# The dt projection of a Mamba-style layer in four column tiles, with an f32 matmul that adds the parts

## The edit

The dt weights are laid out as 16 blocks of 128x32, with the 8 heads in the first 8 columns and zeros behind them. Block k writes the 32 PSUM rows from `k % 4 * 32`, so that each column tile sums four blocks. ScalarE copies the bank to `rN`, which grows from 72 to 128 rows, and a new step `dc` multiplies it by a constant f32 matrix `sum4` that adds the four parts and writes the heads three times. c1 reads that product. The steps c1, c2 and c3 each move behind a block of b.

```diff
-    out += [("dt", m), ("c1", m), ("b", m, 0)] + gate[0]
+    out += [("dt", m), ("b", m, 0), ("dc", m), ("c1", m)] + gate[0]
...
-    out += [("c2", m), ("b", m, 1)] + gate[1]
-    out += [("c3", m), ("b", m, 2), ("es", m, 0), ("es", m, 1)] + sq[0:2] + gate[2]
+    out += [("b", m, 1), ("c2", m)] + gate[1]
+    out += [("b", m, 2), ("c3", m), ("es", m, 0), ("es", m, 1)] + sq[0:2] + gate[2]
...
     if kind == "dt":
+        return "dte", a[0] + 1
+    if kind == "dc":
         return "dtr", a[0] + 1
...
-        wdt = ST("wdt", [128, KI * RW], BF16)
+        wdt = ST("wdt", [128, KI * 32], BF16)
...
-        rN = ST("rN", [RW, CH], F32)
+        rN = ST("rN", [128, CH], F32)
...
+        sum4 = ST("sum4c", [128, RW], F32)
...
# TensorE
                     for k in range(KI):
-                        mm = e.matmul(pb[0:RW, :], wdt[:, k * RW:(k + 1) * RW],
+                        p0 = k % 4 * 32
+                        mm = e.matmul(pb[p0:p0 + 32, :], wdt[:, k * 32:(k + 1) * 32],
                                       xc[m % 2][:, k * CH:(k + 1) * CH],
-                                      start=(k == 0), stop=(k == KI - 1))
+                                      start=(k < 4), stop=(k >= KI - 4))
                     mm.then_inc(sem["big"], 1)
+                elif kind == "dc":
+                    m = s[1]
+                    e.wait_ge(sem["dte"], m + 1)
+                    e.matmul(bigbank(s)[0:RW, :], sum4[:], rN[:], start=True, stop=True
+                             ).then_inc(sem["big"], 1)
...
# ScalarE
+                elif kind == "dt":
+                    m = s[1]
+                    e.wait_ge(sem["big"], NBIG[s] + 1)
+                    if m > 0:
+                        e.wait_ge(sem["pc"], NSMALL[("ct", m - 1)] + 1)
+                        e.wait_ge(sem["es"], m)
+                    e.activation(out=rN[:], in_=bigbank(s)[:], func=AF.Copy
+                                 ).then_inc(sem["dte"], 1)
...
# VectorE
-                    pb = bigbank(("dt", m))
-                    e.wait_ge(sem["big"], NBIG[("dt", m)] + 1)
+                    pb = bigbank(("dc", m))
+                    e.wait_ge(sem["big"], NBIG[("dc", m)] + 1)
...
# constants
+    sum4 = np.zeros((128, RW), np.float32)
+    for c in range(4):
+        for r in (0, 32, 64):
+            for h in range(HEADS):
+                sum4[c * 32 + h, r + h] = 1.0
...
+def _dt_cols(w):
+
+    out = np.zeros((128, KI, 32), np.float32)
+    out[:, :, 0:HEADS] = w.reshape(HEADS, KI, 128).transpose(2, 1, 0)
+    return out.reshape(128, KI * 32)
```

More of the change, by code:

```diff
@@ L226 @@
 STEPS += last_steps()
-BIG = [s for s in STEPS if s[0] in ("x", "z", "dt", "b", "c", "f", "o", "g")]
+BIG = [s for s in STEPS if s[0] in ("x", "z", "dt", "dc", "b", "c", "f", "o", "g")]
 SMALL = [s for s in STEPS if s[0] in ("Bt", "G", "D", "Y", "E", "es", "ct", "gn")]
@@ L282, in build_program @@
     dWbc = nc.dram_tensor("Wbc", [8 * 128, INNER], F32, kind="ExternalInput").ap()
-    dWdt = nc.dram_tensor("Wdt", [128, KI * RW], F32, kind="ExternalInput").ap()
+    dWdt = nc.dram_tensor("Wdt", [128, KI * 32], F32, kind="ExternalInput").ap()
     dbdt = nc.dram_tensor("b_dt", [RW, 1], F32, kind="ExternalInput").ap()
@@ L295, in build_program @@
     dselg = nc.dram_tensor("selg", [RW, 4 * 128], BF16, kind="ExternalInput").ap()
+    dsum4 = nc.dram_tensor("sum4", [128, RW], F32, kind="ExternalInput").ap()
     dhalf = nc.dram_tensor("half", [128, 2], F32, kind="ExternalInput").ap()
@@ L416, in ysl @@
             return t[:, off + c0:off + c0 + n]
-        NLOADS = 13
+        NLOADS = 14
         def sp_prog(e):
@@ L424, in sp_prog @@
                              (bdt, dbdt), (acol, dloga), (dcol, ddpar), (gnw, dgnw),
-                             (gnb, dgnb), (half, dhalf)):
+                             (gnb, dgnb), (half, dhalf), (sum4, dsum4)):
                 e.dma_start(out=out[:], in_=in_).then_inc(sem["cload"], 16)
@@ L763, in pe_prog @@
                     for su in range(NSUB):
-                        e.matmul(pb[:, su * 40:(su + 1) * 40], rN[:, su * SUB:(su + 1) * SUB],
+                        e.matmul(pb[:, su * 40:(su + 1) * 40], rN[0:RW, su * SUB:(su + 1) * SUB],
                                  identf[:], start=True, stop=True)
@@ L1144, in dve_prog @@
                         e.wait_ge(sem["es"], m)
-                    e.tensor_scalar(out=rN[:], in0=rB[:], scalar1=acol[:], scalar2=None,
+                    e.tensor_scalar(out=rN[0:RW, :], in0=rB[:], scalar1=acol[:], scalar2=None,
                                     op0=ALU.mult).then_inc(sem["dta"], 1)
@@ L1151, in dve_prog @@
                         sl = slice(su * SUB, (su + 1) * SUB)
-                        e.tensor_tensor_scan(out=rS[:, sl], data0=onesr[:], data1=rN[:, sl],
+                        e.tensor_tensor_scan(out=rS[:, sl], data0=onesr[:], data1=rN[0:RW, sl],
                                              initial=0.0, op0=ALU.mult, op1=ALU.add
@@ L1158, in dve_prog @@
                     e.wait_ge(sem["ss"], NSUB * (m + 1))
-                    e.tensor_sub(out=rN[:], in0=rA[:], in1=rS[:]).then_inc(sem["nx0"], 1)
+                    e.tensor_sub(out=rN[0:RW, :], in0=rA[:], in1=rS[:]).then_inc(sem["nx0"], 1)
                     e.wait_ge(sem["nx0"], m + 1)
@@ L1352, in _consts @@
     half = (np.arange(128)[:, None] // 64 == np.arange(2)[None, :]).astype(np.float32)
-    return dict(ident=ident, identf=identf, negr=negr, sel=sel, selg=selg, half=half)
+    sum4 = np.zeros((128, RW), np.float32)
[3 more added lines that the diff above has]
+                sum4[c * 32 + h, r + h] = 1.0
+    return dict(ident=ident, identf=identf, negr=negr, sel=sel, selg=selg, half=half,
+                sum4=sum4)
+def _dt_cols(w):
+    out = np.zeros((128, KI, 32), np.float32)
+    out[:, :, 0:HEADS] = w.reshape(HEADS, KI, 128).transpose(2, 1, 0)
+    return out.reshape(128, KI * 32)
 def _rows(a):
@@ L1391 @@
             wbc.reshape(8, 128, KI, 128).transpose(0, 3, 2, 1).reshape(8 * 128, INNER)),
-        Wdt=np.ascontiguousarray(
-            _rows(L0_attn_Wdt).reshape(RW, KI, 128).transpose(2, 1, 0).reshape(128, KI * RW)),
+        Wdt=_dt_cols(L0_attn_Wdt),
         b_dt=_rows(L0_attn_b_dt.reshape(HEADS, 1)),
```

## What the kernel has to compute

```python
x = x + 0.5 * ffn(layernorm(x), weight)          # weight 1024 x 1024, sign
u = layernorm(x)
xs = silu(causal_conv(u @ Wx.T)); z = u @ Wz.T    # 2048 channels
b = xs @ Wb.T; c = xs @ Wc.T                      # 8 heads x 64 states each
dt = softplus(xs @ Wdt.T + b_dt)                  # 8 heads: 8 x 2048 weights
# scan: state = exp(dt * a) * state + dt * b * xs ;  y = c . state
out = groupnorm(y + d * xs) * silu(z)
x = x + out @ Wout.T
x = x + 0.5 * ffn(layernorm(x), weight)
```

## The kernel as it stood

| | |
|---|---|
| median of 3 runs | 3041.33 us (2898.2 to 3278.53) |
| the profiled execution | 2901.59 us |
| its span, slowest of 8 cores | 2900.0 us (2877.4 to 2900.0) |
| granted TensorE clock, by core | 0.973 to 0.978 |
| busy: TensorE, its weight loads | 2644.0 us (91%), 1325.9 us (46%) |
| busy: VectorE, ScalarE, GpSimd | 69%, 47%, 16% |
| chain of work that ended last | TensorE 84%, DMA 7%, VectorE 4%, issue 3% |

### Its profile

The page is one execution under the profiler, slowest core; times in us unless marked ns, Lnnn a source line. Parts: engine busy times, 40 slices in busy tenths (PEclk is TensorE's granted clock), DMA queues, the critical chain, the costliest instruction groups (busy, mean ns, idle before and its releaser), DMA issues.

```text
span 2900.0 us, 51150 instructions; the slowest of 8 cores (2877.4 to 2900.0 us)
## 1 busy us (share of the span) xinstructions
PE 2644.0 (91%) x14728; PEld 1325.9 (46%) x14728; DVE 1990.2 (69%) x3475; ACT 1376.1 (47%) x2622; POOL 457.8 (16%) x975
## 2 busy tenths in 40 slices
PE   0669999999999999999999999999887899999998
PEld 0224545545454554545454554545444444444443
DVE  1446777877778686777777777777655767666764
ACT  1235564655656465555556465565553233323330
POOL 2001212212121221212112121221211000000000
PEclk9979999999999999999999999999988999999999
DMA  9575455455535546544545735544766576677653
GB/s 154 99 122 144 120 131 146 113 149 140 138 117 138 150 110 147 137 119 135 117 119 136 163 117 144 139 128 133 179 151 191 158 225 184 190 215 222 183 150 113
DMA packets 447220, 425.37 MB, mean 147 GB/s; under 512 B 346140, under 2 KB 378980, under 8 KB 437092
## 3 DMA queue, kind: packets, MB, share of 16 engines
q1 hardware_dynamic: 412708, 251.93, 33.9%
q0 software_dynamic: 34240, 170.18, 22.8%
HBM read 224.68 MB, written 155.19 MB: 131 GB/s over the span
## 4 chain that ended last, share of the span: by engine, by line
PE 84%; DMA 7%; DVE 4%; issue 3%; ACT 1%; SPq 1%; DVEq 0%; ACTq 0%; POOLq 0%
PE pb L700 28%; PE pb L740 15%; PE pb L754 15%; PE pb L725 13%; PE pb L825 3%; DMA sp_z<-zst 2%; PE pb L829 2%; PE pb L711 2%; PE pb L843 2%; DMA uF<-ut 2%; DMA halfc<-half 1%; DMA xtm<-ut 1%; DVE acc L1120 1%; PE pb L785 1%; PE pb L781 1%
## 5 line engine op out<-in xcount | busy, mean ns | idle before, releaser
L1120 DVE SCALAR_TENSOR_TENSOR acc<-xp,cwc,acc 128x512 f32<-128x512 bf16 x768 | 571.9, 751 | 180.3 <-ACT acc L911 114.4
L700 PE MATMUL pb<-uF,wz 128*128 128x512 bf16 x2048 | 486.3, 381 | 28.2 <-ACT zst L931 28.2
L700 PE MATMUL pb<-uF,wx 128*128 128x512 bf16 x2048 | 485.9, 385 | 17.9 <-DMA uF<-ut 17.9
L725 PE MATMUL pb<-xc,wr 128*128 128x512 bf16 x2048 | 455.6, 382 | 5.2 <-DMA wr<-sp_wbc 5.2
L740 PE MATMUL pb<-wf,xtm 128*128 128x512 bf16 x1024 | 242.6, 381 | 91.5 <-DMA xtm<-ut 91.5
L700 PEld LDWEIGHTS pb<-uF,wx 128*128 128x128 bf16 x2048 | 202.7, 99 | 268.1 <-issue 33.9
L700 PEld LDWEIGHTS pb<-uF,wz 128*128 128x128 bf16 x2048 | 198.4, 98 | 258.2 <-issue 34.4
L725 PEld LDWEIGHTS pb<-xc,wr 128*128 128x128 bf16 x2048 | 200.6, 98 | 247.5 <-issue 14.3
L740 PE MATMUL pb<-wf,uF 128*128 128x512 bf16 x1024 | 227.1, 383 | 5.2 <-DMA uF<-ut 5.2
L754 PE MATMUL pb<-wz,xc 128*128 128x512 bf16 x1024 | 224.9, 382 | 5.6 <-DVE xc L1303 5.6
L754 PE MATMUL pb<-wz,wx 128*128 128x512 bf16 x1024 | 226.0, 382 | 2.1 <-DVE wx L1303 2.1
(11 more groups left out here) (139 smaller groups left out, 3265.4 us busy)
## 6 DMA issues: line engine op xcount, KB each, us to landing
wr<-sp_wbc POOLq DMA_DIRECT2D x125, 512.0 KB, 4.9
sp_xc<-xc SPq DMA_DIRECT2D x64, 512.0 KB, 3.1
sp_z<-zst SPq DMA_DIRECT2D x128, 256.0 KB, 2.7
sp_y<-xc SPq DMA_DIRECT2D x64, 512.0 KB, 4.7
xb<-x POOLq DMA_DIRECT2D x16, 1024.0 KB, 10.4
sp_x<-xb SPq DMA_DIRECT2D x16, 1024.0 KB, 4.4
wx<-sp_y POOLq DMA_DIRECT2D x8, 2048.0 KB, 11.9
wx<-sp_z POOLq DMA_DIRECT2D x8, 2048.0 KB, 10.5
```

The costliest lines, as they stand in the source:

```text
L700: mm = e.matmul(pb[:], w_[:, lo:lo + 128], uF[:, k * CH:(k + 1) * CH], start=(k == 0), stop=(k == KD - 1))
L725: mm = e.matmul(pb[:], wr[:, lo + k * 128:lo + (k + 1) * 128], xc[m % 2][:, k * CH:(k + 1) * CH], start=(k == 0), stop=(k == KI - 1))
L1120: e.scalar_tensor_tensor(out=acc[ot % 2][:], in0=xp[:, lo + k:lo + k + CH], scalar=cw[:, ot * 4 + k:ot * 4 + k + 1], in1=acc[ot % 2][:], o ...
```

## Expected

The prediction took TensorE, busy 91% of the span, as the bound. Per chunk 3.6 - 1.4 - 1.0 = 1.2 us, less 0.1, times 16 chunks saved 18 us off 2898: 2880 us, between 2858 and 2925.

## Measured

The kernel now needs 1.8% more time.

| | before | after |
|---|---|---|
| all runs, median | 2980.72 us (2898.2 to 3278.53) | 2998.28 us (2953.89 to 3286.7) |
| ratio, undisturbed runs | | 1.0181, 95% interval 1.014 to 1.0222 |
| the profiled execution, its span | 2901.59, 2900.0 us | 2953.89, 2951.1 us |
| granted TensorE clock, by core | 0.973 to 0.978 | 0.963 to 0.968 |
| TensorE busy | 2644.0 us (91%) | 2623.7 us (89%) |

The medians hold executions in which a die ran at a lower clock; the ratio leaves them out, and the undisturbed runs after took 2953.9 to 2965.4 us. The kernel became 1.8% slower, some 50 us, although TensorE has less to do.

A forecast was written before the change was run, and what follows sets the result against it.

The forecast's parts named there:

- The four tiles take 1.4 us instead of 3.62.: TensorE, dt projection of each chunk: its 16 matmuls in column tiles would fall from 3.62 to 1.4 us.
- The f32 matmul takes 1.0 us.: TensorE, added once per chunk: one f32 matmul of 512 columns, with load and slower passes, would cost 1.0 us.
- The 0.1 us for switching tile shapes: TensorE, each chunk: 0.1 us taken off the net saving of 1.2 us for switching tile shapes.
- The copy of 0.6 us moves c1 1.5 us later.: ScalarE copy of 0.6 us and c1 one b block later: VectorE would start c1 some 1.5 us later.
- c2 stood behind the normalized rows, so most of the delay is absorbed.: VectorE: c2 at 1096.14 already stood behind rows at 1095.68 waiting for a transfer, absorbing most of c1's 1.5 us delay.
- 0.6 us of slack is left of 1.8.: Scan's last row ends at 1103.60; TensorE, wanting it at 1105.4, would arrive near 1104.2, leaving 0.6 us of 1.8.
- The way to slower: TensorE, dt: four column tiles run one after the other, f32 matmul and switches on top, 1.1 us x 16, about 2916 us.

## Looking back

### Why the prediction was wrong

The forecast was 2880 us, 18 less than before, with 2858 to 2925 as its range. The kernel went the other way, to 1.0181 of the time before (1.014 to 1.0222), with single runs of 2954 to 2965 us.

The main cause: TensorE, done earlier with dt, waited 58.5 us for the decays in es, 3.9 us on average in each of 15 chunks, where it had waited 0.5 us in all. c2, the step that makes them, stood in VectorE's order behind two normalized rows of the next chunk that wait for transposes, and these became late because the next weight load now ran beside them. Behind these waits TensorE's granted clock fell. With the two rows and their transposes moved behind c3, and nothing else changed, the wait fell to 6.7 us and the time to 2892 to 2904 us. With the load alone held back, the wait fell to 19.8 us and the time to 2926 to 2944 us.

Point by point:

- "The four tiles take 1.4 us instead of 3.62." Right in kind and too careful in size: 1.05 us, 16.8 us in all, 3.4 times as fast. By the Trainium skill (TensorE: Matmul & The Clock Gate, "Measured speedup vs the span model") three column tiles had a measured speedup of 2.38; the four here did better for their number, 3.4.
- "The f32 matmul takes 1.0 us." Right: 1.02 us, 16.3 in all. The 0.1 us for switching tile shapes had no row behind it, and no idle time shows there where the records are complete: the next b block started 0.98 us after the first dt matmul.
- "The copy of 0.6 us moves c1 1.5 us later." Right: 0.59 us, and c1 went from 4.02 to 5.57 us after dt.
- "c2 stood behind the normalized rows, so most of the delay is absorbed." This is the step that failed. The delay of c1 itself did little: with the rows out of the way c2 ran 8.77 us after dt, earlier than the 9.35 of before. But the prediction took the rows as fixed at their old times. They hang on transfers, and what TensorE finishes early starts another transfer: the 512 KB weight load moved from 3.8 to 1.45 us behind the first transpose, the fourth row from 8.4 to 9.6 us after dt to 11.2 to 13.1, and c2 from 9.35 to 12.50 (means). With the load held back until the third row was written, c2 was at 9.71 again.
- "0.6 us of slack is left of 1.8." The slack was taken at the last reader of the decays, ct. The first one, the es matmul, had 1.3 us in chunk 7 (es ready at 1099.80, wanted at 1101.10) and 0.8 on average, and TensorE's arrival there moved up by 1.45 us. So even with the load held back TensorE waited 19.8 us in all for es.
- Not in the sum at all: the clock. Behind the 4.43 us wait of chunk 7 the granted clock stood at 0.50 and then 0.71 for some four microseconds. On average TensorE took 1.8 us a chunk more from es to ct than before. The Trainium skill (TensorE: Matmul & The Clock Gate, "What's actually happening") says that recent activity sets how many clock pulses reach the array; the trace agrees with 0.50 behind the 4.43 us gap and 1.00 in the same stretch before the change.
- "The way to slower: the tiles run one after the other, 2916 us." They did not, so this was the wrong danger, though well priced: with all 16 matmuls in one tile the kernel ran at 1.0083 of before (1.0036 to 1.013), 1.5 us a chunk more, where 1.1 was forecast. That it beats the four-tile kernel, with 2.58 us more of matmuls in each chunk, shows how far the loss is from TensorE's own work.

The saving was there: with the rows out of the way chunks 1 to 14 took 16.7 us less than before, on average over the eight cores of one execution of each, and the slowest core (1769.8 us) beat the fastest of before (1772.5). That this kernel as a whole is faster than the one before is not settled: its ratio of 0.9877 has an interval of 0.9749 to 1.0004.

### What to carry to other kernels

A faster engine starts the transfers behind its work sooner. Before booking a saving, list which transfers each finished block releases, and see which other transfers they will now run beside and who stands in line behind those. In an in-order engine a step that others wait for should not stand behind one that waits for a transfer. And slack is to be read at the first reader of a chain, not at the last.

### What the runs showed of the hardware

- Four column tiles of 128x32 with 512 columns: 16 bf16 matmuls in 1.05 us against 3.63 us in a single tile. Going back to 128x128 weights left no idle time: the next block started 0.98 us after the first of the 16 (1097.46 to 1098.44 with the rows behind c3).
- An f32 matmul of 512 columns leaves two records and takes 1.02 us, against 0.23 for bf16 (3.63 / 16).
- One load of 512 KB that starts 1.45 us after the first of four SBUF transposes: the second row behind the transposes started 11.2 to 13.1 us after dt, and 8.3 to 10.2 with the load held back, in each of chunks 1 to 14. With the load 3.8 us behind the first transpose, before the change, that row started at 8.4 to 9.6 us; with the load 4.0 us behind it, all dt matmuls in one column tile, the row waited for a transpose in one chunk of 14, for 2.06 us.
